# Selector rows copied whole, gate weights joined on GpSimd, gate-chain stores reordered in an mLSTM and expert kernel

**Profile.** One profiled execution on the slowest core, in us unless ns is written; L12 is line 12 of the kernel. 1 busy time (PEld: TensorE's weight loads), 2 busy tenths in 40 slices (PEclk: granted clock), 3 DMA queues, 4 the chain that ended last, 5 costly groups with the idle time before them and its releaser, 6 DMA issues.

```text
span 748.4 us, 19660 instructions
## 1 busy us (share of the span) xinstructions
PE 632.9 (85%) x6956; PEld 509.6 (68%) x6956; DVE 521.7 (70%) x1404; ACT 382.3 (51%) x995; POOL 410.1 (55%) x437
## 2 busy tenths in 40 slices
PE   2934789989998873159999999999999999999991
PEld 1412456656666562038898989989898998989891
DVE  9963998998899877955566665656666565666651
ACT  2753778878788863244444444434434443443430
POOL 6053699998999990023344455354535535454333
PEclk9975655565556655569999999999999999999996
DMA  9824888997898961193696968779696877959552
GB/s 293 291 67 126 230 278 276 311 283 226 284 315 280 283 213 49 21 378 121 204 343 188 277 196 284 260 236 333 182 292 199 288 237 245 329 165 314 188 118 22
DMA packets 83587, 172.60 MB, mean 231 GB/s; under 512 B 14305, under 2 KB 47970, under 8 KB 83490
## 3 DMA queue, kind: packets, MB, share of 16 engines
q1 hardware_dynamic: 61570, 133.42, 53.8%
q0 software_dynamic: 13216, 17.87, 12.6%
q10 hardware_dynamic: 8704, 20.06, 7.0%
HBM read 133.69 MB, written 38.14 MB: 230 GB/s over the span
## 4 chain that ended last, share of the span: by engine, by line
PE 55%; POOL 21%; DVE 9%; issue 7%; DMA 3%; ACT 3%; SPq 1%; POOLq 0%; DVEq 0%; ACTq 0%
PE bank L1118 47%; POOL whl L516 8%; POOL x L749 3%; POOL vp L597 2%; POOL x L752 2%; PE bank L1112 2%; POOL qE L613 2%; POOL kw L605 2%; DMA out<-res,TS 2%; DVE rowjb L237 1%; PE bank L1161 1%; PE bank L330 1%; DVE R L994 1%; DMA EB<-e_d 1%; ACT qT L313 1%
## 5 line engine op out<-in xcount | busy, mean ns | idle before, releaser
L1118 PE MATMUL bank<-xh,w 128*128 128x256 bf16 (+2 forms) x2024 | 255.5, 246 | 1.1 <-DVE xl L1186 1.1
L1118 PE MATMUL bank<-xl,w 128*128 128x256 bf16 (+2 forms) x1012 | 217.0, 246 | 0.0
L1100 POOL DMA_INDIRECT out<-res,TS x73 | 115.3, 1579 | 147.7 <-DMA out<-res,TS 83.2
L1214 ACT ACTIVATE sg<-bank 128x256 f32<-128x256 f32 (+2 forms) x236 | 83.4, 353 | 209.2 <-PE bank L1118 209.2
L1118 PEld LDWEIGHTS bank<-xh,w 128*128 128x128 bf16 x2024 | 168.4, 98 | 15.6 <-issue 1.3
L1093 POOL DMA_INDIRECT xg<-y_d,TG x73 | 71.6, 981 | 123.6 <-DVE cwt L1181 61.8
L1264 DVE TENSOR_TENSOR hf<-sg,bank 128x256 f32<-128x256 f32 (+1 forms) x180 | 69.9, 388 | 82.7 <-ACT sg L1214 81.7
L1118 PE MATMUL bank<-w,hh 128*128 128x256 bf16 x756 | 122.9, 273 | 0.0
L516 POOL TENSOR_TENSOR whl<-wst,whl 128x408 bf16<-128x408 f32 x96 | 96.3, 1027 | 38.7 <-ACT whl L501 38.7
L1118 PEld LDWEIGHTS bank<-xl,w 128*128 128x128 bf16 x1012 | 97.5, 98 | 6.9
L1118 PE MATMUL bank<-w,hlo 128*128 128x256 bf16 x315 | 85.9, 273 | 0.0
(11 more groups left out here) (218 smaller groups left out, 1105.3 us busy)
## 6 DMA issues: line engine op xcount, KB each, us to landing
w<-w_d SPq DMA_DIRECT2D x37, 1408.0 KB
w<-w_d SPq DMA_DIRECT2D x37, 768.0 KB, 7.5
wst<-in_wts SPq DMA_DIRECT2D x32, 612.0 KB, 5.9
w_d<-whl ACTq DMA_DIRECT2D x32, 612.0 KB, 7.2
vb<-in_kv SPq DMA_DIRECT2D x8, 528.0 KB, 5.1
xa<-in_x SPq DMA_DIRECT2D x8, 512.0 KB, 7.9
kT<-in_kv SPq DMA_DIRECT2D x8, 512.0 KB, 8.8
xc<-in_x SPq DMA_DIRECT2D x8, 512.0 KB, 8.1
```

The lines of the kernel that those rows point to most:

```text
L1100: nc.gpsimd.indirect_dma_start(out, bass.IndirectOffsetOnAxis(ap=TS[a:z, c:c + 1], axis=0), res[s % 3][a:z, j, :], None, bounds_check=TOK ...
L1118: mm = nc.tensor.matmul(dst, l, r, start=(n == 0), stop=(n == len(pairs) - 1))
L1214: nc.scalar.activation(sg[n % 2][0:K, 0:W], bank[0:K, 2 + n % 4, 0:W], ACT.Silu).then_inc(f_sg, 1)
```

**Timings so far.**

- median of three runs: 750.1 us (749.66 to 751.5)
- profiled execution: 750.19 us, span 748.4 us
- busy: PE 632.9 us, DVE 521.7, POOL 410.1, ACT 382.3
- chain that ended last: PE 55%, POOL 21%, DVE 9%, issue 7%, DMA 3%, ACT 3%
- its largest lines: PE L1118 47%, POOL whl L516 8%, POOL x L749 3%
- data moved in the first two fortieths of the span: 293 and 291 GB/s

**Reference program.**

```python
x = x + tanh(g_xattn[0]) * mlstm(layernorm(x), ctx, ctx, ...)   # 8 batches of 512 x 256, 8 heads
x = x + tanh(g_ffn[0])   * moe(layernorm(x), ...)               # 9 experts, top 2, hidden 704

# mlstm, for one batch
ig, fg = gates(concat[q, k, v])
cs = cumsum(log_sigmoid(fg))
log_D = where(tril, cs[:, :, None] - cs[:, None, :], -inf) + ig[:, None, :]
m = max(log_D, -1)
C = (q @ k.T / sqrt(32)) * exp(log_D - m)
h = C / (maximum(abs(C.sum(-1)), exp(-m)) + 1e-6) @ v
out = layernorm(h) * ln_scale
```

**Modification.** The zeroing memsets of `mx` on GpSimd go; the ScalarE copies that wrote the 12 selector rows now write all 24 rows of `mx`, with a selector whose lower rows are zero. Half of these copies (the first buffer's) stay in the norm stage, the other half come after the gate chain. The gate weights are joined on GpSimd instead of VectorE. `gsc` is loaded first, under a semaphore of its own. In the gate chain two of the splits move from GpSimd to ScalarE, VectorE makes the parts of `mp` first, and SyncE stores all six parts before the decays. The load of weight piece 3 and the lower halves of pieces 1 and 2 come later.

```diff
-                for q in range(2 * HG):
-                    nc.gpsimd.memset(mx[w][:, q // HG, q % HG, :], 0.0).then_inc(s_mz, 1)
...
-        def wwin_dve(dve):
-            dve.wait_ge(s_small, 16 * 6)
+        def wwin_pool(pool):
+            pool.wait_ge(s_small, 16 * 5)
...
-                nc.scalar.copy(mx[w][0:12, q // HG, q % HG, :], sel12[:, q % HG:q % HG + 1].to_broadcast([12, S])).then_inc(s_sel, 1)
+                nc.scalar.copy(mx[w][:, q // HG, q % HG, :], sel12[:, q % HG:q % HG + 1].to_broadcast([24, S])).then_inc(s_sel, 1)
...
             w_store(act, 0)
             w_hi_act(act, 1)
-            act.wait_ge(g_dve, 6)
+            act.wait_ge(g_dve, 3)
+            nc.scalar.copy(ap[0][:, :], ga[:, :]).then_inc(g_ap, 1)
+            act.wait_ge(g_pl, 1)
+            nc.scalar.copy(ap[1][:, :], r1[:, :]).then_inc(g_ap, 1)
+            act.wait_ge(g_dve, 11)
...
         def g_sync(sp):
-            for k in range(3):
-                sp.wait_ge(g_pl, (1, 3, 4)[k])
+            for k, (made, n) in enumerate(((g_ap, 1), (g_ap, 2), (g_pl, 2))):
+                if k == 2:
+                    sp.wait_ge(g_dve, 10)
+                    sp.dma_start(m_d[:, :, 2, :], mp[2][:, :]).then_inc(g_am, 16)
+                sp.wait_ge(made, n)
                 sp.dma_start(a_d[:, k, :, :], ap[k][:, :]).then_inc(g_am, 16)
-                sp.wait_ge(g_dve, (7, 13, 14)[k])
-                sp.dma_start(m_d[:, :, k, :], mp[k][:, :]).then_inc(g_am, 16)
-                if k == 0:
-                    sp.wait_ge(g_act, 4)
-                    sp.dma_start(dec_d, gdx[:, :]).then_inc(g_dec, 16)
-                    sp.wait_ge(g_act, 5)
-                    sp.dma_start(e_d, gE[:, :]).then_inc(g_e, 16)
+                if k < 2:
+                    sp.wait_ge(g_dve, (5, 9)[k])
+                    sp.dma_start(m_d[:, :, k, :], mp[k][:, :]).then_inc(g_am, 16)
+            sp.wait_ge(g_act, 4)
+            sp.dma_start(dec_d, gdx[:, :]).then_inc(g_dec, 16)
+            sp.wait_ge(g_act, 5)
+            sp.dma_start(e_d, gE[:, :]).then_inc(g_e, 16)
...
         def _(sp):
-            for n in range(2, NAHEAD + 1):
-                w_sync(sp, n)
+            w_sync(sp, 2)
             g_sync(sp)
...
             b_e_sync(sp, 0)
+            for n in range(3, NAHEAD + 1):
+                w_sync(sp, n)
...
         def _(act):
...
-                mx_act(act, n)
+                if n < HG:
+                    mx_act(act, n)
             w_hi_act(act, 0)
             g_actf_all(act)
             b_vh_act(act, 0)
             w_hi_act(act, 2)
+            for n in range(HG, 2 * HG):
+                mx_act(act, n)
             w_store(act, 1)
             b_exp_act(act, 0)
...
         def _(pool):
             consts_pool(pool)
+            wwin_pool(pool)
             sets_pool(pool)
             pool.wait_ge(s_lsg, 1)
             w_pool(pool, 0)
             g_pool(pool)
-            w_pool(pool, 1)
             b_v_pool(pool, 0)
             pool.wait_ge(g_cols, 2)
             b_kw_pool(pool, 0)
-            for n in range(2, NAHEAD):
+            for n in range(1, NAHEAD):
                 w_pool(pool, n)
```

More of the change, by code:

```diff
@@ L91, in build @@
         upperb = sb("upperb", [P, P], BF16); onesb = sb("onesb", [P, P], BF16)
-        maskb = sb("maskb", [P, P], BF16); sel12 = sb("sel12", [12, HG])
-        selt = sb("selt", [12, HG]);
+        maskb = sb("maskb", [P, P], BF16); sel12 = sb("sel12", [24, HG])
+        selt = sb("selt", [24, HG]);
         eps_c = sb("eps_c", [P, 1]); neps_c = sb("neps_c", [P, 1]); revj = sb("revj", [P, NE]); one_c = sb("one_c", [P, 1])
@@ L156, in build @@
         attn_ctx.close()
-        s_iota = sem("s_iota"); s_const = sem("s_const"); s_small = sem("s_small"); s_tanh = sem("s_tanh")
+        s_iota = sem("s_iota"); s_const = sem("s_const"); s_small = sem("s_small"); s_gs = sem("s_gs"); s_tanh = sem("s_tanh")
         s_set = sem("s_set"); s_set1 = sem("s_set1"); s_wz = sem("s_wz"); s_mz = sem("s_mz"); s_sel = sem("s_sel"); s_wwin = sem("s_wwin"); s_lsg = sem("s_lsg")
@@ L163, in build @@
         a_tr = sem("a_tr"); a_qt = sem("a_qt"); a_gp = sem("a_gp")
-        g_act = sem("g_act"); g_pl = sem("g_pl"); g_dve = sem("g_dve"); g_am = sem("g_am"); g_col = sem("g_col")
+        g_act = sem("g_act"); g_pl = sem("g_pl"); g_ap = sem("g_ap"); g_dve = sem("g_dve"); g_am = sem("g_am"); g_col = sem("g_col")
         g_dec = sem("g_dec"); g_e = sem("g_e"); s_dec = sem("s_dec"); g_cols = sem("g_cols")
@@ L209, in consts_pool @@
             for w in range(2):
-                for q in range(2 * HG):
-                    nc.gpsimd.memset(mx[w][:, q // HG, q % HG, :], 0.0).then_inc(s_mz, 1)
-            for w in range(2):
                 for g in range(2):
@@ L243, in consts_dve @@
             dve.wait_ge(s_const, 9)
-            nc.vector.tensor_tensor(selt[:, :], identf[0:12, 0:4], identf[0:12, 4:8], ALU.add).then_inc(s_const, 1)
+            nc.vector.tensor_tensor(selt[:, :], identf[0:24, 0:4], identf[0:24, 4:8], ALU.add).then_inc(s_const, 1)
             dve.wait_ge(s_const, 10)
-            nc.vector.tensor_tensor(sel12[:, :], selt[:, :], identf[0:12, 8:12], ALU.add).then_inc(s_const, 1)
+            nc.vector.tensor_tensor(sel12[:, :], selt[:, :], identf[0:24, 8:12], ALU.add).then_inc(s_const, 1)
             nc.vector.memset(neps_c[:, :], N_EPS).then_inc(s_const, 1)
             nc.vector.tensor_scalar(revj[:, :], rowj[:, 0:NE], -1.0, 16.0, ALU.mult, ALU.add).then_inc(s_const, 1)
-        def wwin_dve(dve):
-            dve.wait_ge(s_small, 16 * 6)
-            dve.wait_ge(s_wz, 1)
+        def wwin_pool(pool):
+            pool.wait_ge(s_small, 16 * 5)
+            pool.wait_ge(s_wz, 1)
             for n, i in enumerate((1, 0)):
@@ L256, in wwin_dve @@
                 gate = wg[:, :, i * NH:(i + 1) * NH]
-                nc.vector.tensor_copy(dst[:, 0:2, :], gate[:, 0:2, :]).then_inc(s_wwin, 1)
-                nc.vector.tensor_tensor(dst[:, 2:4, :], gate[:, 2:4, :], gate[:, 4:6, :], ALU.add).then_inc(s_wwin, 1)
+                nc.gpsimd.tensor_copy(dst[:, 0:2, :], gate[:, 0:2, :]).then_inc(s_wwin, 1)
+                nc.gpsimd.tensor_tensor(dst[:, 2:4, :], gate[:, 2:4, :], gate[:, 4:6, :], ALU.add).then_inc(s_wwin, 1)
         def mx_act(act, i):
@@ L262, in mx_act @@
             for q in (i % HG * 2, i % HG * 2 + 1):
-                act.wait_ge(s_mz, w * 2 * HG + q + 1)
-                nc.scalar.copy(mx[w][0:12, q // HG, q % HG, :], sel12[:, q % HG:q % HG + 1].to_broadcast([12, S])).then_inc(s_sel, 1)
+                nc.scalar.copy(mx[w][:, q // HG, q % HG, :], sel12[:, q % HG:q % HG + 1].to_broadcast([24, S])).then_inc(s_sel, 1)
         def lsg_dve(dve):
             dve.wait_ge(s_tanh, 1)
+            dve.wait_ge(s_small, 16 * 5)
             nc.vector.tensor_scalar(lsg[:, :], lnr[:, :], tg[:, 0:1], None, ALU.mult).then_inc(s_lsg, 1)
         def consts_act(act):
-            act.wait_ge(s_small, 16 * 6)
+            act.wait_ge(s_gs, 16)
             nc.scalar.activation(tg[:, :], gs[:, :], ACT.Tanh).then_inc(s_tanh, 1)
@@ L318, in a_pe_bias @@
         def a_pe_bias(pe):
-            pe.wait_ge(s_small, 16 * 6)
+            pe.wait_ge(s_small, 16 * 5)
             nc.tensor.matmul(GATES, fib_s[0:1, :], ones_row[0:1, :], start=True, stop=False)
@@ L365, in g_actf_all @@
             w_hi_act(act, 1)
-            act.wait_ge(g_dve, 6)
+            act.wait_ge(g_dve, 3)
[3 more added lines that the diff above has]
+            act.wait_ge(g_dve, 11)
             nc.scalar.activation(gdx[:, :], gd[:, :], ACT.Exp).then_inc(g_act, 1)
-            act.wait_ge(g_dve, 9)
+            act.wait_ge(g_dve, 12)
             nc.scalar.activation(gE[:, :], g2[:, :], ACT.Exp).then_inc(g_act, 1)
-            act.wait_ge(g_dve, 10)
+            act.wait_ge(g_dve, 13)
             nc.scalar.activation(gw[:, :], g1[:, :], ACT.Exp).then_inc(g_act, 1)
-            act.wait_ge(g_dve, 11)
+            act.wait_ge(g_dve, 14)
             nc.scalar.activation(gn[:, :], g3[:, :], ACT.Exp, scale=-1.0).then_inc(g_act, 1)
@@ L391, in g_pe_all @@
             b_s_pe(pe, 0)
-            pe.wait_ge(s_sel, 4 * HG)
+            pe.wait_ge(s_sel, 2 * HG)
             b_dl_pe(pe, 0)
@@ L411, in g_dvef @@
             me = c4(gm)[:, :, P - 1]
+            V.tensor_scalar(mp[0][:, :], gm[:, :], -1.0, None, ALU.mult).then_inc(g_dve, 1)
             V.memset(gd[:, 0:1], 0.0).then_inc(g_dve, 1)
+            dve.wait_ge(g_dve, 5)
+            V.scalar_tensor_tensor(r2[:, :], gm[:, :], -1.0, mp[0][:, :], ALU.mult, ALU.subtract).then_inc(g_dve, 1)
+            V.memset(g2[:, 0:P], 0.0).then_inc(g_dve, 1)
+            dve.wait_ge(g_dve, 7)
+            V.tensor_copy(mp[1][:, :], r2[:, :]).then_inc(g_dve, 1)
+            V.memset(bank[:, 4:6, UO:UO + HG * DV], 0.0).then_inc(b_uz, 1)
+            dve.wait_ge(g_dve, 9)
+            V.tensor_tensor(mp[2][:, :], r2[:, :], mp[1][:, :], ALU.subtract).then_inc(g_dve, 1)
```

(41 more changed lines are left out.)

**Predicted.** The prediction took norm stage, gate chain and transfers ahead of attention as bounding the first slot, whose shift reaches the end: 750.1 - 7.5 - 5 = 737.6 us; predicted 737.5 us, range 731 to 744.

**After the run.** Run time went down by 1.6%.

With the change the kernel takes 739.04 us (median of four runs, 735.59 to 739.87) against 750.8 us (749.66 to 751.5, four runs): ratio 0.9839, 95% interval 0.9808 to 0.9869, or 11.8 us less. The profiled execution took 738.62 us, its span is 736.4 us.

The account below looks back on a forecast made before the run.

Parts of the forecast that it names:

- the way to the end: After the first slot: waits run mostly over GpSimd, then TensorE, so an earlier first slot moves the end by nearly the same.
- The first term: Norm stage: without the sixteen memsets the constants are done near 5 us and statistics start near 6; gain about 7.5 us.
- the second: Gate transfers: weight load behind the stores and sums ready earlier land EB about 7 us sooner; net gain about 5 us.
- VectorE's pace holds after that; the loads, 8.4 MB, end near 27 us, ahead of it: Norm stage, after statistics start near 6 us: VectorE sets the pace, and the loads stay ahead of it.
- The 0.8 us that I gave to the copies moved out of this stage: End of the norm stage: the removed copies there give some 0.8 us more.
- SyncE's wait of 10.78 us: Gate stores: SyncE hangs 10.78 us on weight loads ahead of them and issues the first at 57.9 us.
- the sums ready earlier: Gate chain: with the load behind the stores, one of two reasons EB can land about 7 us sooner.
- EB for the end of this chain: Gate chain and transfers: the chain ends in EB, for which GpSimd waits until 77.77 us in the kernel before.
- about 2 us to the eight mask copies: ScalarE before the first exponential: eight copies, 1.13 us a pair, 4.5 us in all; about 2 of the 7 us lost.

**Why the prediction was right, and where its terms were off.**

The forecast was 737.5 us from two gains, 7.5 us in the norm stage and 5 us in the gate chain and its transfers. Measured: 739.04 us against 750.8. The direction, the size and the way to the end were right. The first term was 2.6 us too large and the second 1.0 us too small, and the slots added about 1 us that the forecast put at nothing. That the sum (12.5 us forecast, 11.8 measured) came nearer than its first term is luck.

**The main cause** is the removal of GpSimd's sixteen memsets. They held VectorE's first cast for 9.69 us; without them it takes 2.21 us. Their removal alone, put into the kernel before, gave 745.19 us, 0.76% or about 5.7 us, about half of the 11.8 us. Moving one weight load behind the gate stores in SyncE's order, alone, gave 0.41%, about 3 us; both together gave 742.77 us. The rest, some 3.4 us, is for the larger part the deferral of one weight piece on GpSimd: with that alone undone the changed kernel took 741.82 us. What the splits moved to ScalarE, the gate weights moved to GpSimd and `gsc` loaded first bring by themselves was not run.

**Norm stage, 7.5 us forecast, 4.88 us measured.** The stage is the time up to the first gate activation. The statistics did start near 6 us (5.67), but the step "VectorE's pace holds after that; the loads, 8.4 MB, end near 27 us, ahead of it" failed. It compared the end of all loads with the end of all work, while the third x block, queued behind two key blocks, arrived only at 12.4 us and VectorE, which takes its program in order, stood before it. With the x blocks loaded one pair further ahead, the same bytes, the stage ended 2.0 us sooner. Behind that block it was not VectorE that set the pace: in the chain of waits of the changed kernel the time from 14.95 us to the gate activation at 39.10 is TensorE's, but for ScalarE's part from 22.34 to 25.88. The 0.8 us that I gave to the copies moved out of this stage cannot be told from these marks: 39.67 us with them back and 39.10 without differ by less than two kernels with the same norm stage (43.98 and 44.74). The trace does show a wait that goes with them: VectorE waits 1.03 us for ScalarE before its last block with the copies there, and not without.

**Gate chain and transfers, 5 us forecast, 5.98 us measured** from the first gate activation to the first exponential. That SyncE's wait of 10.78 us held the stores was right, but ending it alone brought 2.45 us of this stretch: the stores then waited for the mp parts on VectorE. What the forecast left in "the sums ready earlier" is a second contention of the same kind: GpSimd's weight piece ran beside VectorE's gate sums, the last of which took 3.46 us against 0.68 in the changed kernel. With the piece back in its old place in the changed kernel, the stretch was 22.19 us instead of 19.90, the cast of the second mp part 3.05 us instead of 1.22 and the subtraction behind it 1.11 instead of 0.66. Making the mp parts first, which I then took for the cause, is not enough to shorten the stretch: with the mp parts first and the piece back it was 22.19 us, against 22.81 with the memsets gone and the weight load moved, and nothing else. The last gate store then left 12.90 us behind the gate activation instead of 15.64, but the first exponential stood behind the mask copies on ScalarE until 61.59 us. The forecast took EB for the end of this chain. So it was in the kernel before, where the first product that reads it waited until 77.77 us; in the changed kernel that product starts at 63.90 without a wait.

**What is given back.** I gave about 2 us to the eight mask copies ahead of the first exponential. That size was right: the mask product that the first exponential reads ended at 56.70 us (56.10 + 0.60) and the exponential started at 59.00, 2.3 us later, against 0.04 us in the kernel before (69.82 and 69.86). But putting the copies back into the norm stage changed nothing (739.25 us): ScalarE then waits 3.60 us for the store of the deferred weight piece. The deferral that frees VectorE is also what ScalarE waits for. What it would give to have the copies back and that store behind the exponential was not run.

**Passing through.** The slots did keep the gain: 10.9 us at the first exponential, 12.7 us at the last weight pieces, 12.0 us at the end of the span. What the slots added, 1 to 2 us, is not explained here; runs of the changed kernel lie 4 us apart.

**What to carry to other kernels.**

Look at short setup work on GpSimd against VectorE's first casts: a constant that takes 9.69 us for 128x128 elements is a wait on the other engine, though the trace shows it as busy time. When a stage is moved forward, check each transfer that it takes in order, not only the last one. And where an engine's queue mixes urgent stores with waits for background work, the background goes behind them; but look at which other queue then waits for that background work.

**What the runs showed of the hardware.**

In seven of the eight profiles VectorE's first cast did not get in between GpSimd's memsets. In the kernel before it began at 1.70 us, the twenty memsets of 0.5 us each ended at 11.28, and the cast at 11.39; with four memsets, ending at 3.83, it ended at 3.91. The Trainium skill, page "SBUF — State Buffer", section "Who interferes with whom", says that a VectorE cast whose operands meet certain conditions can use the port pair that it shares with GpSimd, and that the engine that issues first has the pair for its whole instruction while the other blocks. The trace agrees on the block; it shows more than one instruction's length, 9.69 us against memsets of about 0.5 us. The exception is the changed kernel with GpSimd's weight piece back in its old place: there the cast did get in between, and the memsets took the longer. What decides between the two is open.

```profile
1.70 0.81 DVE L234 CAST rowjb<-rowj 128x128 bf16<-128x128 f32 x1
...
1.92 2.27 POOL L211 MEMSET asb<- 24x512 bf16 x4
```

The same is seen with GpSimd instructions that read two tensors. VectorE's cast of the second mp part, 64x512 f32 to bf16, took 0.42 us beside an idle GpSimd (the kernel before, at 58.05 us), 1.22 us beside one subtraction on GpSimd (the changed kernel) and 3.05 us where the weight piece followed that subtraction. So the changed kernel still spends about 0.8 us of this cast waiting; no run tried to win that back.
